# Own orders of work units for TensorE, ScalarE and VectorE in a two-layer graph kernel

**Profiler page.** One profiled execution on the slowest core, in us unless ns is written; L12 is line 12 of the kernel. 1 busy time (PEld: TensorE's weight loads), 2 busy tenths in 40 slices (PEclk: granted clock), 3 DMA queues, 4 the chain that ended last, 5 costly groups with the idle time before them and its releaser, 6 DMA issues.

```text
span 1546.8 us, 30460 instructions
## 1 busy us (share of the span) xinstructions
PE 1463.4 (95%) x9376; PEld 1254.1 (81%) x9376; DVE 1154.9 (75%) x2476; ACT 774.2 (50%) x2401; POOL 294.8 (19%) x255
## 2 busy tenths in 40 slices
PE   6699999999999999999999999999999999999874
PEld 5478888888888888888888888888888888888763
DVE  4647887878778787877878787787878778787755
ACT  1626537273563737456283644628365472826421
POOL 1411212112121211212121121211112121121110
PEclk9699999999999999999999999999999999999987
DMA  9737363653835356373545637355473736447010
GB/s 320 244 129 265 125 228 114 213 204 126 293 141 208 134 190 231 122 276 143 207 154 182 238 122 267 134 209 169 162 259 122 258 135 215 160 162 251 28 62 20
DMA packets 119499, 279.30 MB, mean 181 GB/s; under 512 B 8880, under 2 KB 21168, under 8 KB 119472
## 3 DMA queue, kind: packets, MB, share of 16 engines
q1 hardware_dynamic: 119472, 278.96, 51.3%
HBM read 153.10 MB, written 125.83 MB: 180 GB/s over the span
## 4 chain that ended last, share of the span: by engine, by line
PE 82%; issue 6%; DVE 5%; ACT 2%; DMA 2%; POOL 1%; DVEq 0%; ACTq 0%; SPq 0%; POOLq 0%
PE bank_p L813 35%; PE bank_o L813 10%; PE bank_s L813 8%; PE bank_s L861 5%; PE bank_c L950 4%; PE bank_u L950 4%; PE bank_t L870 4%; PE bank_o L881 3%; PE bank_c L961 3%; PE bank_p L961 3%; DVE uw L698 1%; PE bank_o L889 1%; ACT pr L586 1%; DVE st L742 1%; ACT stage L546 1%
## 5 line engine op out<-in xcount | busy, mean ns | idle before, releaser
L526 ACT ACTIVATE pr<-pr,nmax 128x128 f32<-128x128 f32 x768 | 297.6, 393 | 101.1 <-DVE nmax L643 100.0
L683 DVE TENSOR_TENSOR nT_lo<-bank_p,nT_hi 128x512 fp32r<-128x512 f32 x144 | 99.3, 690 | 133.8 <-ACT nT_hi L561 133.5
L813 PE MATMUL bank_p<-hT_hi,w_hi 128*128 128x512 f32 x432 | 179.9, 417 | 6.4 <-POOL hT_lo L473 3.9
L813 PE MATMUL bank_p<-hT_lo,w_hi 128*128 128x512 f32 x432 | 172.6, 400 | 0.0
L813 PE MATMUL bank_p<-hT_hi,w_lo 128*128 128x512 f32 x432 | 172.3, 399 | 0.0
L450 POOL TENSOR_TENSOR xn<-xn,stage 128x512 f32<-128x512 f32 x48 | 61.8, 1287 | 515.8 <-DVE stage L652 515.8
L638 DVE SCALAR_TENSOR_TENSOR pr<-bank_s,bias 128x512 f32<-128x512 f32 x192 | 131.4, 685 | 34.4 <-PE bank_s L861 21.3
L561 ACT ACTIVATE nT_hi<-bank_p 128x512 fp32r<-128x512 f32 x144 | 85.5, 594 | 135.7 <-PE bank_p L813 134.0
L526 ACT ACTIVATION_READ_ACCUMULATOR pr<-pr,nmax 128x1 f32 x768 | 147.2, 192 | 0.0
L643 DVE TENSOR_REDUCE nmax<-pr 128x4 f32<-128x512 f32 x192 | 131.8, 686 | 6.6
L870 PE MATMUL bank_t<-ident,pr 128*128 128x128 f32 x768 | 121.6, 282 | 5.4 <-ACT prT L536 2.0
(11 more groups left out here) (151 smaller groups left out, 3821.6 us busy)
## 6 DMA issues: line engine op xcount, KB each, us to landing
qk_scr<-stage SPq DMA_DIRECT2D x192, 512.0 KB, 4.3
qk<-qk_scr SPq DMA_DIRECT2D x192, 512.0 KB, 5.2
cs<-xT_in SPq DMA_DIRECT2D x16, 768.0 KB, 4.9
xn<-xn_in SPq DMA_DIRECT2D x16, 768.0 KB, 5.4
out_dram<-xn SPq DMA_DIRECT2D x16, 768.0 KB, 7.0
pr<-out_dram SPq DMA_DIRECT2D x16, 768.0 KB, 4.2
out_dram<-cs SPq DMA_DIRECT2D x16, 768.0 KB, 4.8
adj<-adj_in SPq DMA_DIRECT2D x16, 256.0 KB, 5.1
```

The costliest lines, as they stand in the source:

```text
L526: last = eng.activation(pr[:, q % 3, b, :], pr[:, q % 3, b, :], ACT.Exp, bias=nmax[:, q % 3, b:b + 1], accum_out=rsum[:, c, b, j:j + 1])
L683: eng.tensor_tensor(nT_lo[:, m % 2, side, :], nh_bank(l, k)[:, :], nT_hi[:, m % 2, side, :].bitcast(F32), ALU.subtract).then_inc(n_lo_ok, 1)
L813: last = eng.matmul(out, a(c), b(c), start=(c == 0 and n == 0), stop=(c == DC - 1 and n == 2))
```

**Old kernel.**

- time, median of 3: 1549.56 us (1548.97 to 1549.77)
- profiled execution, its time / its span: 1548.48 us / 1546.8 us
- TensorE matmul busy, share of span: 1463.4 us, 95%
- VectorE busy: 1154.9 us, 75%
- ScalarE busy: 774.2 us, 50%
- GpSimd busy: 294.8 us, 19%
- chain that ended last: TensorE / issue / VectorE / ScalarE / DMA: 82% / 6% / 5% / 2% / 2%

**Reference program.**

```python
q, k, v = (split_heads(x @ W + b) for W, b in ((Wq, bq), (Wk, bk), (Wv, bv)))
scores = q @ k.T / sqrt(32) + beta * adj, masked where adj == 0
x = layernorm(x + softmax(scores) @ v)
h = x
for l in range(2):
    u_left = h @ (h @ W_left[l].T).T / sqrt(384); u_right = h @ (h @ W_right[l].T).T / sqrt(384)
    u = u_left * (upper triangle of adj with diagonal) + u_right * adj_tri.T
    e = exp(u) * adj
    ctx = (e / (e.sum(2) + 1e-10)) @ (h @ W_lin[l].T + b_lin[l])
    h = relu(layer_norm(ctx, ln_a[l], ln_b[l]))
out = layernorm(x + h)
```

**Change tried.** The list of turns 1 to 14 stays as it was for SyncE and GpSimd, and TensorE, ScalarE and VectorE each get a list of their own there, which holds only the units the engine has a part in. The two first turns and the two last turns get a list each, which all engines share. The units G, which stood behind the units S2 to S7 of group 0, now stand in the list of turn -1, among the units A and B of group 0. The units' own code is not changed.

```diff
@@ -44,15 +44,39 @@
 LN_EPS, L1_EPS, SUM_EPS = 1e-5, 1e-3, 1e-10
...
-def turn():
...
+def first():
+
+    return [
+        (-1, ("F", 0)), (0, ("S", 0)), (-1, ("F", 1)), (-1, ("M", 1, 0)), (-1, ("E", 1, 0)), (0, ("R", 0)),
+        (0, ("Q", 0)), (0, ("S", 1)), (0, ("S", 2)), (0, ("Q", 1)), (0, ("L", 4)), (0, ("T", 0)), (0, ("L", 5)),
+        (0, ("S", 3)), (-1, ("F", 2)), (0, ("Q", 2)), (0, ("Q", 3)), (0, ("T", 1)), (0, ("T", 2)), (0, ("T", 3)),
+        (1, ("P", 0)), (0, ("V", 0)), (0, ("S", 4)), (0, ("S", 5)), (1, ("P", 1)), (0, ("S", 6)), (1, ("P", 2)),
+        (0, ("L", 6)), (-1, ("N", 1, 0)), (0, ("L", 7)), (0, ("O", 0)), (-1, ("F", 3)), (1, ("I", "adj")),
+        (-1, ("N", 1, 1)), (0, ("L", 8)), (0, ("Q", 4)), (-1, ("F", 4)), (0, ("Q", 5)), (0, ("T", 4)),
+        (0, ("S", 7)), (0, ("Q", 6)), (-1, ("I", "store")), (0, ("T", 5)), (0, ("S", 8)), (0, ("Q", 7)),
+        (-1, ("E", 1, 1)), (0, ("L", 9)), (0, ("T", 6)), (0, ("S", 9)), (0, ("S", 10)), (0, ("Q", 8)),
+        (0, ("T", 7)), (0, ("V", 1)), (0, ("L", 10)), (0, ("L", 11)), (0, ("Q", 9)), (1, ("Z", 0)),
+        (-1, ("U", 1, 0)), (-1, ("N", 1, 2)), (0, ("T", 8)), (1, ("G", 0)), (-1, ("F", 5)), (0, ("S", 11)),
+        (0, ("O", 1)), (0, ("Q", 10)), (0, ("T", 9)), (0, ("Q", 11)), (1, ("Z", 1)), (1, ("A", 0)), (0, ("T", 10)),
+        (1, ("G", 1)), (0, ("T", 11)), (-1, ("H", 1, 0)), (0, ("V", 2)), (1, ("Z", 2)), (0, ("O", 2)),
+        (0, ("X", 0)), (-1, ("C", 1, 0)), (-1, ("F", 6)), (1, ("L", 0)), (-1, ("M", 1, 1)), (-1, ("U", 1, 1)),
+        (1, ("A", 1)), (1, ("Z", 3)), (0, ("X", 1)), (-1, ("N", 1, 3)), (-1, ("F", 7)), (1, ("A", 2)),
+        (1, ("A", 3)), (0, ("D", 0)), (-1, ("C", 1, 1)), (0, ("D", 1)), (0, ("D", 2)), (-1, ("H", 1, 1)),
+        (1, ("A", 4)), (1, ("I", "xT")), (0, ("N", 0, 0)), (0, ("N", 0, 1)), (1, ("G", 2)), (-1, ("C", 1, 2)),
+        (-1, ("F", 8)), (0, ("N", 0, 2)), (0, ("N", 0, 3)), (-1, ("F", 9)), (1, ("G", 3)), (0, ("U", 0, 0)),
+        (-1, ("C", 1, 3)), (0, ("N", 0, 4)), (0, ("N", 0, 5)), (0, ("H", 0, 0)), (0, ("U", 0, 1)), (0, ("U", 0, 2)),
+        (0, ("M", 0, 0)), (0, ("H", 0, 1)), (1, ("L", 1)), (0, ("M", 0, 1)), (0, ("E", 0, 0)), (1, ("L", 2)),
+        (0, ("H", 0, 2)), (-1, ("H", 1, 2)), (1, ("L", 3)), (0, ("H", 0, 3)), (0, ("E", 0, 1)), (0, ("C", 0, 0)),
+        (-1, ("N", 1, 4)), (0, ("C", 0, 1)), (1, ("Z", 4)), (0, ("C", 0, 2)), (0, ("C", 0, 3)), (0, ("Y", 0)),
+        (0, ("Y", 1)), (1, ("A", 5)), (0, ("Y", 2)), (0, ("Y", 3)), (0, ("Y", 4)), (-1, ("U", 1, 2)),
+        (-1, ("H", 1, 3)), (-1, ("N", 1, 5)), (-1, ("F", 10)), (0, ("I", "adjT")), (0, ("Y", 5)), (1, ("B", 0)),
+        (1, ("B", 1)), (0, ("W", 0)), (0, ("W", 1)), (1, ("B", 2)), (-1, ("F", 11)), (-1, ("I", "x1")),
+        (1, ("Z", 5)), (0, ("W", 2)), (1, ("G", 4)), (1, ("B", 3)), (0, ("I", "xn")), (1, ("G", 5)),
+        (0, ("I", "keep")),
+    ]
...
+def steady():
...
+def last():
+
+    return [
...
+        (1, ("P", 0)), (0, ("S", 0)), (0, ("Q", 0)), (0, ("S", 1)), (-1, ("N", 1, 0)), (0, ("S", 2)), (0, ("Q", 1)),
+        (-1, ("N", 1, 1)), (0, ("T", 0)), (0, ("S", 3)), (0, ("L", 4)), (1, ("Z", 0)), (1, ("A", 0)), (0, ("Q", 2)),
+        (0, ("Q", 3)), (0, ("S", 4)), (1, ("P", 1)), (-1, ("N", 1, 2)), (1, ("A", 1)), (0, ("S", 5)), (0, ("T", 1)),
...
+def steady_tensor():
+
+    return [
+        (0, ("S", 0)), (0, ("S", 1)), (-1, ("N", 1, 0)), (0, ("S", 2)), (-1, ("N", 1, 1)), (0, ("S", 3)),
+        (0, ("T", 0)), (0, ("S", 4)), (-1, ("N", 1, 2)), (0, ("T", 1)), (-1, ("U", 1, 0)), (0, ("S", 5)),
+        (0, ("T", 2)), (-1, ("N", 1, 3)), (0, ("T", 3)), (0, ("S", 6)), (0, ("S", 7)), (0, ("V", 0)), (0, ("T", 4)),
+        (-1, ("N", 1, 4)), (0, ("O", 0)), (0, ("T", 5)), (0, ("S", 8)), (-1, ("U", 1, 1)), (0, ("T", 6)),
+        (0, ("S", 9)), (-1, ("N", 1, 5)), (0, ("T", 7)), (0, ("S", 10)), (0, ("S", 11)), (0, ("V", 1)),
+        (0, ("T", 8)), (-1, ("H", 1, 0)), (-1, ("U", 1, 2)), (0, ("O", 1)), (0, ("T", 9)), (-1, ("H", 1, 1)),
+        (0, ("T", 10)), (-1, ("H", 1, 2)), (0, ("T", 11)), (-1, ("H", 1, 3)), (0, ("V", 2)), (-1, ("C", 1, 0)),
+        (0, ("O", 2)), (-1, ("C", 1, 1)), (1, ("A", 0)), (-1, ("C", 1, 2)), (1, ("A", 1)), (-1, ("C", 1, 3)),
+        (0, ("D", 0)), (0, ("D", 1)), (0, ("D", 2)), (1, ("A", 2)), (0, ("N", 0, 0)), (0, ("N", 0, 1)),
+        (0, ("N", 0, 2)), (0, ("N", 0, 3)), (0, ("U", 0, 0)), (0, ("N", 0, 4)), (0, ("N", 0, 5)), (0, ("U", 0, 1)),
+        (0, ("H", 0, 0)), (0, ("H", 0, 1)), (0, ("U", 0, 2)), (0, ("H", 0, 2)), (0, ("H", 0, 3)), (1, ("A", 3)),
+        (0, ("C", 0, 0)), (0, ("C", 0, 1)), (0, ("C", 0, 2)), (0, ("C", 0, 3)), (1, ("A", 4)), (1, ("A", 5)),
+        (1, ("B", 0)), (0, ("W", 0)), (0, ("W", 1)), (0, ("W", 2)), (1, ("B", 1)), (1, ("B", 2)), (1, ("B", 3)),
+    ]
...
+def steady_scalar():
+
+    return [
+        (0, ("Q", 0)), (-1, ("N", 1, 0)), (0, ("Q", 1)), (-1, ("N", 1, 1)), (0, ("Q", 2)), (0, ("T", 0)),
+        (0, ("Q", 3)), (0, ("T", 1)), (-1, ("N", 1, 2)), (0, ("Q", 4)), (0, ("T", 2)), (0, ("T", 3)), (0, ("Q", 5)),
+        (0, ("O", 0)), (-1, ("N", 1, 3)), (0, ("T", 4)), (1, ("P", 0)), (0, ("Q", 6)), (0, ("T", 5)), (0, ("Q", 7)),
+        (0, ("T", 6)), (0, ("Q", 8)), (0, ("T", 7)), (-1, ("N", 1, 4)), (-1, ("N", 1, 5)), (1, ("P", 1)),
+        (0, ("Q", 9)), (0, ("T", 8)), (1, ("P", 2)), (0, ("O", 1)), (0, ("Q", 10)), (0, ("T", 9)), (0, ("Q", 11)),
+        (-1, ("E", 1, 0)), (0, ("T", 10)), (-1, ("E", 1, 1)), (0, ("T", 11)), (0, ("O", 2)), (-1, ("C", 1, 0)),
+        (-1, ("C", 1, 1)), (-1, ("C", 1, 2)), (1, ("A", 0)), (-1, ("C", 1, 3)), (0, ("D", 0)), (0, ("D", 1)),
+        (0, ("D", 2)), (1, ("A", 1)), (0, ("N", 0, 0)), (0, ("N", 0, 1)), (0, ("N", 0, 2)), (1, ("A", 2)),
+        (0, ("N", 0, 3)), (0, ("N", 0, 4)), (0, ("N", 0, 5)), (0, ("E", 0, 0)), (0, ("E", 0, 1)), (1, ("A", 3)),
+        (0, ("C", 0, 0)), (0, ("C", 0, 1)), (0, ("C", 0, 2)), (0, ("C", 0, 3)), (1, ("A", 4)), (1, ("A", 5)),
+        (0, ("W", 0)), (0, ("W", 1)), (0, ("W", 2)),
+    ]
...
+def steady_vector():
+
+    return [
+        (0, ("S", 0)), (0, ("S", 1)), (-1, ("N", 1, 0)), (0, ("S", 2)), (0, ("S", 3)), (-1, ("N", 1, 1)),
+        (0, ("S", 4)), (-1, ("N", 1, 2)), (0, ("S", 5)), (0, ("S", 6)), (-1, ("N", 1, 3)), (0, ("S", 7)),
+        (0, ("S", 8)), (0, ("O", 0)), (0, ("S", 9)), (-1, ("N", 1, 4)), (0, ("S", 10)), (-1, ("N", 1, 5)),
+        (0, ("S", 11)), (-1, ("H", 1, 0)), (-1, ("M", 1, 0)), (-1, ("M", 1, 1)), (0, ("O", 1)), (-1, ("H", 1, 1)),
+        (-1, ("H", 1, 2)), (-1, ("H", 1, 3)), (-1, ("E", 1, 0)), (-1, ("E", 1, 1)), (0, ("O", 2)), (0, ("X", 0)),
+        (-1, ("C", 1, 0)), (-1, ("C", 1, 1)), (0, ("X", 1)), (1, ("A", 0)), (0, ("D", 0)), (0, ("D", 1)),
+        (0, ("D", 2)), (-1, ("C", 1, 2)), (1, ("A", 1)), (-1, ("C", 1, 3)), (-1, ("F", 0)), (0, ("N", 0, 0)),
+        (-1, ("F", 1)), (0, ("N", 0, 1)), (-1, ("F", 2)), (-1, ("F", 3)), (0, ("N", 0, 2)), (-1, ("F", 4)),
+        (1, ("A", 2)), (0, ("N", 0, 3)), (-1, ("F", 5)), (-1, ("F", 6)), (0, ("N", 0, 4)), (-1, ("F", 7)),
+        (-1, ("F", 8)), (0, ("N", 0, 5)), (-1, ("F", 9)), (-1, ("F", 10)), (0, ("H", 0, 0)), (0, ("H", 0, 1)),
+        (-1, ("F", 11)), (0, ("M", 0, 0)), (0, ("M", 0, 1)), (0, ("H", 0, 2)), (0, ("H", 0, 3)), (0, ("E", 0, 0)),
+        (0, ("E", 0, 1)), (0, ("C", 0, 0)), (1, ("A", 3)), (0, ("C", 0, 1)), (0, ("C", 0, 2)), (0, ("C", 0, 3)),
+        (0, ("Y", 0)), (1, ("A", 4)), (0, ("Y", 1)), (0, ("Y", 2)), (0, ("Y", 3)), (0, ("Y", 4)), (0, ("Y", 5)),
+        (1, ("A", 5)), (1, ("B", 0)), (0, ("W", 0)), (0, ("W", 1)), (0, ("W", 2)), (1, ("B", 1)), (1, ("B", 2)),
+        (1, ("B", 3)),
     ]
...
@@ -271,20 +382,18 @@
         w1_stage = [hl[:, 0:DC, 0:D], cs[:, 0:DC, 0:D]]
         w1_src = [w[l].rearrange("(c p) n -> p c n", p=P) for l in range(L) for w in (wl_d, wr_d, wlin_d)]
 
-        def over_turns(eng, unit):
+        def over_turns(eng, unit, middle):
 
 
             for i in (-1, 0):
-                for shift, u in turn():
-                    if i + shift >= 0:
+                for shift, u in first():
+                    if i + shift == 0 or (i + shift == 1 and u[0] != "G"):
                         unit(u, i + shift)
-                    if i == 0 and u[0] == "S" and 0 <= u[1] - 2 < 3 * L:
-                        unit(("G", u[1] - 2), 0)
             with eng.Fori(1, G - 1) as i:
-                for shift, u in turn():
+                for shift, u in middle:
                     unit(u, i + shift)
             for i in (G - 1, G):
-                for shift, u in turn():
+                for shift, u in last():
                     if i + shift < G:
                         unit(u, i + shift)
...
@@ -414,7 +523,7 @@
-            over_turns(eng, unit)
+            over_turns(eng, unit, steady())
@@ -586,7 +695,7 @@
-            over_turns(eng, unit)
+            over_turns(eng, unit, steady_scalar())
@@ -802,7 +911,7 @@
-            over_turns(eng, unit)
+            over_turns(eng, unit, steady_vector())
```

(2 more changed lines are left out.)

**Predicted.** TensorE was taken to bound the kernel in the middle turns, busy 394.5 of 400 us. The sum was 1549.6 - 8 (loop) - 5 (first turns) - 1 (last turns) = 1535.6, about 1536 us, range 1522 to 1549 us.

**Outcome.** Change in run time: +0.26%.

The time is 1552.62 us (median of 20, 1549.88 to 1554.53) against 1548.9 us for the kernel before, measured again in 20 runs (1545.63 to 1552.03): ratio 1.0026, 95% interval 1.0020 to 1.0033. The change costs 4 us; 1536 us, 13 us less, was forecast.

A forecast was written before the change was run, and what follows sets the result against it.

The forecast's parts named there:

- the chain in the attention of group 0: Attention of group 0: moving the weight splits out frees the load of queries and keys, some 5 to 9 us.
- queueing behind the splits: Projections of group 0: VectorE's parts wait behind the splits and their weight loads while DMA is at 0.94, costing 2 to 4 us.
- the wait of the output transposes behind the last product with the values: Loop: TensorE's 0.7 us wait per turn for ScalarE's copy is covered by another unit, 10 us over 14 turns.
- waits elsewhere: Loop: 2 us taken off the 10 us gain for waits that appear in other places, leaving -8 us.
- the first norm would now feed the transposes earlier: Loop: VectorE's new list ends the first norm ahead of its projection part, so the transposes get input earlier; no size.
- The prediction's way to the slower side: Loop and first projections: ScalarE's waits and weight loads cost time, no wait is gained on balance, about 1556 us; chance slower 0.09.
- the weight loads that stall the first projections: First projections, half of the slower case: the moved weight loads stall them by 5 us; chance slower 0.09.
- ScalarE that starves TensorE in every turn: Loop, half of the slower case: in-order ScalarE's waits starve a TensorE unit by about 1 us per turn; chance slower 0.09.
- the 1 us that was forecast: Last turns: the same dependent work in the new order, with TensorE busy 34.9 of 40 us in one stretch, gives -1 us.

**Why the prediction was wrong.**

**The main cause.** The kernel is 4 us slower because the splits of the second-layer weights (a weight lands, VectorE copies its high part, GpSimd subtracts for the low part) stand among the first projections of queries and keys. That is turn -1, which ends with the first score matmul of group 0; turn 0 holds the attention of that group, turns 1 to 14 are the loop, and 15 and 16 the end. With the splits moved alone, on the kernel before, the time is 1556.0 us (ratio 1.0047, 1.0032 to 1.0063); with the old first turns put back into the kernel after it is 1546.6 us (0.9986, 0.9977 to 0.9995). The three parts of the change, taken from the runs that hold one or two of them, are +0.40% for the first turns (the difference of the full change and the run with the old first turns), +0.05% for the loop (its ratio's interval, 0.9995 to 1.0015, holds 1) and -0.17% for the last turns: together +0.28%, and +0.26% was measured. What this sum tests is that the loop and the last turns one by one, -0.12%, agree with both together, -0.14%.

**The first turns: the right mechanism, the wrong sizes, and so the wrong sign.** The prediction said that the chain in the attention of group 0 would be freed of a copy, a subtraction and a blocked load of queries and keys, worth 5 to 9 us, and that queueing behind the splits would cost 2 to 4 us, net -5 us. The cost in turn -1 was 9.2 to 9.7 us: the first score matmul starts at 46.1 us with the splits moved alone and at 46.7 us in the full change, instead of 37.0 us. Both terms were mis-sized.

- The 2 to 4 us of cost, for which no sum was given, is about VectorE's own time for two or three copies of 1.35 us (an estimate); the arrival of the weights and what SyncE's list holds back were not priced. The first copy waits for its weight, which lands at 19.0 us, and VectorE's part of the first projection, ready at 16.1 us, stands behind it until 20.4 us. TensorE needs that part to free the bank for its third product and waits 3.8 us. SyncE takes part as well: its list has two waits for GpSimd's low part of a weight among the stores of queries and keys, and two weight loads (384 x 384 x 4 bytes, 590 KB each) are issued between these stores, at 23.1 and 25.5 us, in a turn in which the DMA share is 0.93. ScalarE's fifth and sixth query and key outputs wait for stores to land until 31.9 and 36.2 us; before, they started at 27.5 and 30.6 us. The Trainium skill, page "PSUM — Partial Sum Buffer", section "Engine vs sequencer instructions", says that the queues of ScalarE, VectorE and GpSimd are strictly first in, first out; the trace agrees, VectorE sits idle for 4.12 us ahead of the weight copy with the other work ready for the last 3 us. How the 9 us divide between VectorE's order, SyncE's order and the shared DMA time was not tried apart.
- The gain was read from the pieces of one chain, as if the move took them out of it. With the splits moved and all else old they are still in it: the fifth weight lands at 46.5 us, 0.4 us after turn 0 has begun, GpSimd's last subtraction ends at 52.9 us, and the load of queries and keys that follows it lands at 63.5 us. TensorE's matmul behind this load starts 17.4 us into turn 0, against 19.8 us before, and turn 0 takes 94.6 us instead of 96.0 us, which is only 0.2 us below the range that the kernels with the old first turns show (94.8 to 97.0 us). In the full change TensorE no longer waits for loads of queries and keys in turn 0 (7.7 us before) and turn 0 gains 4.0 us, but turn 1 gives 1.4 us back. What of this comes from the projections of group 1 that fill gaps there was not tried apart.

**The loop: the removed wait was not the limit.** The prediction counted 0.7 us in each of 14 turns for the wait of the output transposes behind the last product with the values, less 2 us for waits elsewhere, -8 us in all. This step failed: the gain was 0. The wait did go, and the first transpose unit of the first norm grew from 0.44 to 1.13 us; the turn stayed at 90.95 us (90.96 us after). Both units hang on one chain: product with the values, ScalarE's copy, output transposes, division, GpSimd's addition, statistics, the inverse square root on GpSimd, VectorE's scaling. Moving one TensorE unit from behind the first point to ahead of it leaves the work of TensorE over the whole chain as it was. With only that one swap in the kernel before, the ratio is 1.0001 (0.9991 to 1.0010) and the transpose unit takes 1.09 us. With the chain shortened by 1.2 us in the kernel after (the inverse square root left out of it, the first scaling 6.56 us after the start of the product instead of 7.74 us), the unit is back at 0.44 us, the turn is 90.45 us, and the time is 1541.7 us. So the chain, and not the one wait in it, was the limit, and in these runs the new order gained only together with a shorter chain (a shorter chain with the old order was not tried); more TensorE work over all of the chain should do as well, which was not tried. The separate lists may even cost 1 to 2 us of the loop: 1274.4 to 1275.3 us in the three kernels that hold them, 1273.3 to 1273.5 us in the four that do not. The prediction also held that the first norm would now feed the transposes earlier, since VectorE's new list ends the norm ahead of its part of a projection. It did not: in turn 6 VectorE's first scaling starts 7.74 us after the start of the product with the values, against 7.63 us before. And there was next to no slack to use up: before, the last scaling ended at 9.28 us and the second transpose unit started at 9.53 us on the same count (9.65 us in the kernel after), and the first unit's weight loads already waited for the scalings, 2.4 us in 13 turns.

The prediction's way to the slower side had one of its two halves right, the weight loads that stall the first projections (5 us were named, over 9 us measured in turn -1). The other half, ScalarE that starves TensorE in every turn, did not happen: TensorE's listed waits from 200 to 1400 us fell from 11.6 to 4.5 us.

**The last turns** gave more than the 1 us that was forecast, a term mis-sized to the kernel's favour: with their list alone the ratio is 0.9983 (0.9973 to 0.9993), 2.6 us. In the traces turn 15 falls from 90.0 to 86.7 us both there and in the full change.

**What to carry to other kernels.**

Before counting a wait as a gain, follow the chain past it to the next point where the same engine hangs on it: if less slack stands there than the wait is long, filling the wait only moves it, and the period must be compared, not the list of waits. Setup work that an in-order engine does among the first units costs the arrival time of its data and of everything behind it, not only its own duration, so place it behind the units that feed the bottleneck, and look at what stands behind its waits in the list of the engine that issues the loads. Cut a span at the boundaries of the work and measure each part of a three-part change by itself, since here a part that gained 2.6 us was hidden in the total by one that lost 6 us.

**What the runs showed beyond that.**

- Busy time is not work: in the loop TensorE's recorded busy time rose by 7.3 us (1256.8 to 1264.1 us) with the same matmuls and the same 90.95 us per turn, as four short waits in a row hide behind the recorded durations of the transposes (273 ns to 328 ns).
- In turn 15 of the kernel before, the units of the first norm left TensorE with a wait of 2.84 us and another of 1.41 us; from 1453.2 to 1460.0 us the granted clock was 0.50 (1.2 GHz), and the nine matmuls of a product took 4.21 us against 2.1 us at full clock. In the kernel after these waits were shorter or elsewhere, the clock stayed at 1.00 (2.4 GHz) there, and TensorE's busy time in turn 15 was 74.0 us against 76.1 us. So some 2 of the turn's 3.3 us lie in busy time, mostly the slower matmuls, and 1.2 us in less idle time (the gaps sum to 9.98 us before and 8.78 us after).
- The making of the bias, a VectorE operation of 0.42 us in the kernel before, took 2.41 us in the kernel after. It ran from 37.57 to 39.98 us, while GpSimd's subtraction for a split ran from 37.18 to 39.69 us. In the run with only the splits moved it took 1.47 us and also ended 0.3 us behind GpSimd's. The Trainium skill, page "SBUF — State Buffer", section "SBUF: two separate sides", says that VectorE and GpSimd share one pair of ports to the buffer, which the one that starts first holds for its whole instruction; of VectorE's operations this concerns those in a two-port mode or with two inputs in the buffer. The end of the slow operation 0.3 us behind GpSimd's agrees with this. The weight copy at 21.04 us, which also ran beside a subtraction, was not held up (1.34 us); it has one input, and at 1.16 ns per column against 0.82 ns for the undisturbed bias operation it ran at a lower rate, so it may fall outside that rule, but no run shows the modes.
